# Filler matmuls in the last attention batch, a split last scatter, and one expert unpacked per tile

**Trace summary.** One profiled execution on the slowest core, in us unless ns is written; L12 is line 12 of the kernel. 1 busy time (PEld: TensorE's weight loads), 2 busy tenths in 40 slices (PEclk: granted clock), 3 DMA queues, 4 the chain that ended last, 5 costly groups with the idle time before them and its releaser, 6 DMA issues. The chain is left out here.

```text
span 344.2 us, 6934 instructions
## 1 busy us (share of the span) xinstructions
PE 286.5 (83%) x1690; PEld 224.8 (65%) x1691; DVE 221.3 (64%) x723; ACT 168.5 (49%) x399; POOL 173.8 (50%) x243
## 2 busy tenths in 40 slices
PE   0879989999999999999998988988498989989300
PEld 0546667677677687676766768887487978978200
DVE  4358566895978968779465554868275656756123
ACT  0435657557475674664742424555155656655100
POOL 4780512667678575775736215547533433434312
PEclk9999999999999999999996565999699999999655
DMA  5930400405004032030210002111212121120083
GB/s 161 283 49 3 140 2 10 133 10 152 12 32 140 0 115 56 25 110 1 75 61 10 23 9 62 34 48 39 70 37 60 44 64 44 52 58 25 0 261 104
DMA packets 24027, 22.49 MB, mean 65 GB/s; under 512 B 7325, under 2 KB 20502, under 8 KB 24000
## 3 DMA queue, kind: packets, MB, share of 16 engines
q1 hardware_dynamic: 21344, 16.71, 17.2%
q0 software_dynamic: 2656, 5.47, 5.4%
HBM read 15.65 MB, written 6.80 MB: 65 GB/s over the span
## 5 line engine op out<-in xcount | busy, mean ns | idle before, releaser
L586 POOL DMA_INDIRECT results<-kvq x39 | 38.5, 988 | 57.1 <-DVE kvq L946 54.1
L1020 ACT ACTIVATE prob<-sm,negmax 128x768 f32<-128x768 f32 x32 | 30.0, 937 | 54.1 <-DVE negmax L671 54.1
L1225 PEld LDWEIGHTS O_ps<-kvq,pT 128*128 128x128 f32 x384 | 49.0, 204 | 8.9 <-issue 8.9
L1225 PE MATMUL O_ps<-kvq,pT 128*128 128x64 f32 x384 | 53.3, 292 | 0.0
L671 DVE CUSTOM_DVE_ANT_0 sm<-S_ps,mbias,nrq 128x768 f32<-128x768 f32 x32 | 32.4, 1013 | 23.5 <-PE S_ps L1203 12.7
L497 POOL DMA_INDIRECT sorted_rows<-rows_out,pos x32 | 32.3, 1009 | 14.5 <-POOL rows_out L487 7.2
L1202 PE MATMUL S_ps<-kT,qT 64*128 64x512 f32 x64 | 38.0, 675 | 1.1 <-DVE kT L641 0.2
L1366 PE MATMUL O_ps<-w_parts,hT_hi 115*128 x117 | 33.8, 357 | 6.2 <-DVE kvq L946 5.6
L1366 PEld LDWEIGHTS O_ps<-w_parts,hT_hi 115*128 115x128 f32 x117 | 22.6, 193 | 12.4 <-issue 11.5
L940 DVE TENSOR_TENSOR hT_lo<-M,hT_hi 114x384 fp32r<-114x384 f32 x39 | 21.7, 556 | 10.6 <-ACT hT_hi L1129 10.6
L512 POOL TENSOR_TENSOR rms<-ssf,neghalf 128x8 f32<-128x8 f32 x16 | 27.1, 1693 | 1.3
(11 more groups left out here) (193 smaller groups left out, 709.7 us busy)
## 6 DMA issues: line engine op xcount, KB each, us to landing
w_in<-in_w SPq DMA_DIRECT2D x8, 342.0 KB
w_last<-in_w_last SPq DMA_DIRECT2D x8, 342.0 KB
kvq<-sorted_rows SPq DMA_DIRECT2D x39, 65.0 KB, 1.9
cs<-in_ctx SPq DMA_DIRECT2D x8, 192.0 KB, 4.4
w_in<-in_w SPq DMA_DIRECT2D x8, 172.5 KB
kvq<-results SPq DMA_DIRECT2D x2, 640.0 KB, 5.3
sorted_rows<-pad_row POOLq DMA_DIRECT2D x8, 130.0 KB, 5.9
xs<-in_x SPq DMA_DIRECT2D x8, 128.0 KB, 3.6
```

Source lines behind the costliest of these rows:

```text
L586: nc.gpsimd.indirect_dma_start(out=results[:, :], out_offset=bass.IndirectOffsetOnAxis(ap=xt[q].bitcast(U32)[:, D + 1:ROW], axis=0), in_=y ...
L1020: nc.scalar.activation(prob[q][:], sm[q][:], ACT.Exp, bias=negmax[:, q:q + 1], scale=-1.0, accum_out=den[:, u:u + 1]).then_inc(prob_ready, 1)
L1225: ins = nc.tensor.matmul(O_ps[:, u * DH:(u + 1) * DH], pT[q][:, j * P:(j + 1) * P], kvq[par(b)][:, j, D + h * DH:D + (h + 1) * DH], start= ...
```

**Old kernel.**

| | before |
|---|---|
| median of three runs | 347.74 us |
| the profiled execution: its own time / its span | 346.24 / 344.2 us |
| busy, TensorE / VectorE / ScalarE / GpSimd | 286.5 / 221.3 / 168.5 / 173.8 us |
| granted TensorE clock, 40 slices of the span | 9999999999999999999996565999699999999655 |

**Task.**

```python
# x (8, 256, 128), context (8, 512, 96); 2 heads of 64, keys = 512 context rows + 256 own rows
q = ln @ Wq.T
kv = concatenate([xn @ Wkv.T, ln @ Wlkv.T], axis=1)
attn = where(mask, einsum(rmsnorm(q) * SCALE, rmsnorm(k)), -max)
x = x + softmax(attn) @ v @ Wo.T + bo
# experts on xs = layernorm(x): the two that are farthest from the token, by sqrt of the squared distance
w, sel = top_k(dist(xs, centroid), 2)
w = softmax(w)
for e in range(8):
    h = silu(xs @ Wg[e] + bg[e]) * (xs @ W1[e] + b1[e])
    out = out + we[:, e:e + 1] * (h @ W2[e] + b2[e])
x = x + out
```

**Modification.** It does three things. (1) `keep_busy` takes the bank that it writes and is called in the last two batches: two matmuls of 128x128 by 128x384 at the end of batch 6, one after each of the units 0, 1 and 2 of batch 7; nothing reads what they write to M1. Beside that, step 4 of `pe_post` for batch 5 moves from the end of batch 6 to just behind the first transposes of batch 7, and step 0 for batch 6 moves behind unit 0's product with the values. (2) The four scatters of batch 7, which ran before the send of tile 4, run in two pairs, before the sends of tiles 6 and 7. (3) TensorE keeps the packed word of eight experts in a register, and unpacks one expert at each tile, where it unpacked eight or sixteen at once.

```diff
                 if t == 4:
                     pool_router(p, 7)
                     pool_weights(p, 7)
-                    pool_scatter(p, 7)
+                if t in (6, 7):
+                    pool_scatter(p, 7, (t - 6,))
...
+        def keep_busy(bank_, times):
+
+            for _ in range(times):
+                nc.tensor.matmul(bank_[:, 0:3 * D], eye[:], wqkv_l[:], start=True, stop=True)
+
         def pe_body(t_, b, first=False, last=False, ahead=True):
             n, m, f = after(b, 1), after(b, -1), after(b, 2)
             pe_pT(t_, b, 0)
             if last:
+                pe_post(t_, after(m, -1), 4)
                 t_.wait_ge(before_done, 2 * EARLY)
                 nc.tensor.matmul(M0[:, 0:E], ones[:], before[:], start=True, stop=True).then_inc(counted, 1)
-            if not first:
+            elif not first:
                 pe_post(t_, m, 0)
             pe_scores(t_, b, 1)
             pe_pv(t_, b, 0)
+            if last:
+                pe_post(t_, m, 0)
+                keep_busy(M1, 1)
             if not last:
                 pe_prep(t_, n, 4)
                 pe_prep(t_, n, 5)
...
             if not first:
                 pe_post(t_, m, 1)
+            if last:
+                keep_busy(M1, 1)
             if not last:
                 pe_prep(t_, n, 6)
             pe_pT(t_, b, 2)
             pe_scores(t_, b, 3)
             pe_pv(t_, b, 2)
+            if last:
+                keep_busy(M1, 1)
             if not last:
                 pe_prep(t_, n, 7)
             pe_pT(t_, b, 3)
...
-            if not first:
+            if not first and (ahead or last):
                 pe_post(t_, m, 4)
             if ahead:
                 pe_prep(t_, f, 2)
                 pe_prep(t_, f, 3)
-
-        def keep_busy(times):
-
-            for _ in range(times):
-                nc.tensor.matmul(Ta[:, 0:3 * D], eye[:], wqkv_l[:], start=True, stop=True)
+            elif not last:
+                keep_busy(M1, 2)
...
             def group(g):
 
-                n = t_.value_load(group_at[0:1, bass.ds(lin(g, 1, 0), 1)], min_val=0, max_val=E ** RING - 1)
-                return [(n >> (3 * k)) & (E - 1) for k in range(RING)]
+                return t_.value_load(group_at[0:1, bass.ds(lin(g, 1, 0), 1)], min_val=0, max_val=E ** RING - 1)
+
+            def member(n, k):
+                return (n >> (3 * k)) & (E - 1)
 
             experts = {}
+            packed = [None]
 
             def tile(t):
 
-                if isinstance(t, int):
-                    if t == 0:
-                        experts[0] = expert_of(0)
-                    elif t < TAKEN and t % RING == 1:
-                        experts.update(zip(range(t, t + RING), group(t // RING)))
-                    elif t == TAKEN + LOOPS * RING:
-                        experts.update(zip(range(t - RING, t + RING), group(GROUPS + LOOPS - 1) + group(GROUPS + LOOPS)))
-                elif t[1] == TAKEN:
-                    experts.update(zip(range(TAKEN - RING, TAKEN), group((t[0], GROUPS - 1, 1))))
-                    experts.update(zip(range(TAKEN, TAKEN + RING), group((t[0], GROUPS, 1))))
                 at = t if isinstance(t, int) else t[1]
+                if t == 0:
+                    experts[0] = expert_of(0)
+                elif (at - 1) % RING == 0:
+                    if at >= TAKEN:
+                        behind = group((t[0], GROUPS - 1, 1)) if at == TAKEN else group(GROUPS + LOOPS - 1)
+                        for k in (RING - 2, RING - 1):
+                            experts[at - RING + k] = member(behind, k)
+                    packed[0] = group(t // RING) if isinstance(t, int) else group((t[0], GROUPS, 1))
+                if at:
+                    experts[at] = member(packed[0], (at - 1) % RING)
                 if t != TILES - 1:
                     xT_step(after(t, 1))
```

More of the change, by code:

```diff
@@ L1313, in _ @@
             nc.tensor.matmul(O_ps[:, 0:E], fold_cc[:], cen2[:], start=False, stop=True).then_inc(router_pe, 1)
-            keep_busy(3)
+            keep_busy(Ta, 3)
             pe_prep(t_, 0, 6)
-            keep_busy(2)
+            keep_busy(Ta, 2)
             pe_prep(t_, 0, 7)
-            keep_busy(1)
+            keep_busy(Ta, 1)
             pe_scores(t_, 0, 0)
```

**After the run.** Change in run time: -3.2%.

The changed kernel takes 337.09 us (median of four runs, 336.12 to 337.75) where the kernel before takes 348.22 us (four runs, 346.87 to 353.15): a ratio of 0.9684, with a 95% interval of 0.9644 to 0.9724. The profiled execution took 337.4 us, with a span of 335.5 us. Ratios here are taken over the fast executions of each kernel alone. The kernel before spreads widely: of 19 executions in a later series six took 339.77 to 342.23 us, at mean granted clocks of 0.936 to 0.945, and thirteen 344.55 to 352.14 us, at 0.886 to 0.921.

The account below looks back on a forecast made before the run. The prediction saw two bounds: batch 7 at half clock, and tiles waiting for GpSimd's late sends. It summed 5.5 us from sends, 7 from fillers and some tenths from unpacking to 12.5 us, giving 335.5 us, range 328 to 343.

Parts of the forecast that it names:

- The sends of tiles 4 and 5 go earlier, for 5.5 us: Tiles' wait for GpSimd: split scatters send about 5 us earlier; about 4 idle us back, 1.5 from the clock.
- the later scatters would hold up tiles 14 and 15 a little: Tile loop: scatters moved behind the sends of tiles 4 and 5 delay tiles 14 and 15 at most a little.
- The fillers hold the clock: Batch 7, at half clock before: fillers keep TensorE's clock up; 7 us left after their own cost.
- The feared way out: Clock falls all the same; five fillers cost up to 1.9 us each, 9.5 against the sends' 5.5; near 351 us.
- 5 us for a unit, so 5 us saved over three: Batch 7's units: 5 us each instead of 7.8 at half clock, about 5 us saved over three.
- 3 us more from the last product, the router and the first two tiles: End of batch 7 and first two tiles: 3 us more saved with the clock held.
- 1 us off for the fillers: Last two batches: a filler costs about 0.95 us at full clock, mostly in waits; 1 us taken off.
- Some tenths from the unpacking: Tiles: unpacking one expert at a time saves some tenths of a microsecond.

**Why the prediction was right, and where it missed.**

The forecast was 335.5 us, between 328 and 343, and the kernel took 337.09. Main cause: two separate stalls are gone or short, worth 5.9 and 5.1 us. In batch 7 TensorE no longer runs at half clock (0.50 from 185 to 200 us before, 1.00 after), which shortens the way from the last transposes of batch 6 to the first tile from 32.44 to 26.55 us. And the result of tile 4, whose send has to end before tile 12 can be loaded, is sent at 231.46 us instead of 240.39 (5.5 us earlier beside the tiles, which start earlier too). That takes away TensorE's wait of 4.81 us for tile 12 and shortens tiles 11 to 18 from 25.17 to 20.08 us. Taken alone on the kernel before, the fillers gave 25.38 us in the first stretch and left the second at 25.01; the split scatters gave 20.54 us in the second and left the first at 32.45.

Part of the measured distance is luck. The executions with which the result compares, 346.87 us and more, were all among the longer ones of the kernel before, which in two other series also took 339.77 to 342.53 us in five and six of 19. Beside those the changed kernel would be only 0.8 to 1.6% faster, and had such executions stood in for the kernel before, a gain of over 2% would not have been seen.

- *The sends of tiles 4 and 5 go earlier, for 5.5 us: right.* It was 5.1 us. TensorE's waits for loads give 4.0 of it: 4.81 us for tile 12 before, 0.34 and 0.51 us for tiles 14 and 15 after. The forecast that the later scatters would hold up tiles 14 and 15 a little held as well. With the four scatters together again TensorE waited 4.87 us.
- *The fillers hold the clock: right.* With all else kept but the fillers gone, the clock was 0.50 from 185 to 200 us and the stretch from the last transposes of batch 6 to the first tile took 31.96 us. The feared way out, that the clock falls all the same and each filler costs 1.9 us, was seen for the first two fillers in one trace, that of the changed kernel with the scatters together (2.87 us for the two, instead of 1.51); there the clock came back by 187 us, within the first unit. The new wait for batch 5's count was there, with 0.57 us, and the clock did not fall at it. (The sum for this way out, 347.74 + 9.5 - 5.5, is 351.7 and not 351.)
- *5 us for a unit, so 5 us saved over three: too much.* From the first transposes of batch 7's first unit to those of its last it took 20.73 us before and 16.80 after, 3.9 us saved. The 5 us saved do not follow from the 7.8 and 5 us given for a unit, which over three would be 8.4. Before the change the three units did not take 23.4 us, as the clock was back at about 200.7 us and the third of them took 5.69. What was missed is the cost of the moved steps: the first unit takes 6.26 us, with a wait of 0.57 us for the count of batch 5 and another of 0.74 us, behind the filler, for the exponential. With the steps in their old order the units took 4.98, 5.54 and 4.97 us, 15.5 in all. The stretch up to the first tile was still about the same (26.17 us), as the clock fell earlier behind the last unit; in the kernel before with nothing but the fillers it was 25.38 us. In these traces the moved steps gave nothing.
- *3 us more from the last product, the router and the first two tiles: the step that failed, by its size.* The product and the router gave 2.05 us (6.06 to 4.01 us from the last unit's transposes to the first tile). Then the clock falls in the changed kernel too, at about 205.8 us, behind waits of 0.43, 0.46 and 0.24 us for ScalarE in the last unit, and is back at about 212.6. It is 0.56 from 205 to 212 us. Before, it had fallen at about 204.2 us, in the last unit, and was back at 214.4. So after the start of tile 0 the changed kernel has 6.8 us at half clock where the kernel before has 4.2, and from tile 0 to tile 11 it takes 28.24 us, 0.94 more than before. Of the 3 us 1.1 were left. The prediction took the clock to be held from the fillers on; nothing fills the waits behind the last of them. That these waits let it fall is not shown by a run of its own; in all eight traces it fell between 204 and 209 us.
- *1 us off for the fillers: about right, but another step gave it back.* A single filler took 0.81 to 0.86 us, and TensorE still waited 0.43 to 0.74 us behind it. The two at the end of batch 6 cost 0.70 us: from the last transposes of batch 6 to the first of batch 7 it took 5.74 us with them and 5.04 without, both at full clock. Before the change it was 5.65 us, with a wait of 0.95 us in batch 5's last step, which the change moves away. So only 0.09 us are lost in the end.
- *Some tenths from the unpacking: none.* TensorE's pause at the loop's first tile is 1.21 us with either way of unpacking, and with the old one put back the kernel took 337.34 us.

So batch 7 and the first tiles gave 3.93 + 2.05 - 0.09 - 0.94 = 4.95 us instead of 7, the sends 5.1 instead of 5.5, and the sum is 10.0 us instead of 12.5. The medians differ by 11.1 us. Isolated falls of the clock outside these stretches differ from execution to execution; where they lay in the executions of the medians was not traced, so the last 1.1 us stay open.

**What to carry to other kernels.**

Where TensorE runs at half clock with no idle time left, look at the short waits before the fall: five filler matmuls, most of whose time stood in waits, cost some 0.7 us here by the traces, and with them a stretch of four units ran at full speed. Behind the last filler the clock fell again; going on with them up to the next dense stretch is the next thing to try, which no run here did. On a queue that hands back buffers, put what somebody waits for ahead of what nobody waits for yet, and read the gain from the stretch of the trace in which the wait stood, as whole times can scatter by more than the gain.

**What the runs showed of the hardware.**

The clock falls at places that are the same in the code but not the same from one execution to the next. TensorE pauses 1.2 and 1.5 us at the first two turns of the tile loop in all eight traces; after six of these sixteen pauses the granted clock fell to its lower level (1.2 GHz instead of 2.4), after ten it didn't. From tile 18 to the end it took 81.4 to 81.8 us in the four traces with no fall there, 82.1 and 83.2 with one, and 84.2 and 84.4 with two. The Trainium skill's page "TensorE: Matmul & The Clock Gate" (section "What's actually happening") says that the moment at which the clock changes varies from run to run for one and the same kernel, and names these two levels. The traces agree: in stretches in which it doesn't change the granted clock is 0.50 or 1.00, and the same pauses are followed by a fall in some traces only.

The clock fell behind short waits. In the kernel before, waits of under 1 us each, the longest 0.95 us, stood ahead of the fall at 183.7 us; it lasted until about 200.7 us although TensorE was busy without a break from 185 to 200. But the length of a wait doesn't tell: in the changed kernel waits of 0.74 and 0.57 us in the units were followed by no fall. And in the trace with fillers and the scatters together the clock fell 4.8 us behind a wait of 0.43 us, with TensorE busy almost without a break in between, and was back by 187 us while TensorE worked on.
